# A routed expert layer in 36 tiles in place of 39, eight of them shared by two experts

### What does this kernel compute?

```python
x = x + attention(_layernorm(x), Wq, bq, Wk, bk, Wv, bv, Wo, bo)
x_flat = _layernorm(x).reshape(-1, 128)
w, ind = jax.lax.top_k(x_flat @ Wr, 2)
w = softmax(w)
# for each expert e, weighted by w where e was chosen and 0 elsewhere:
h = gelu(x_flat @ W1[e] + b1[e], approximate=False)     # 128 -> 512
out += c[e][:, None] * (h @ W2[e] + b2[e])              # 512 -> 128
```

### Which lines change?

The expert stage has 12 early tiles as before, then 8 mixed tiles, then 16 late tiles of one expert. A mixed tile holds two halves of 128 rows, each with its own expert, weights and bias. `up` and the gelu of a mixed tile run once for each half; its loads are two transposes and two row loads. The table is made for both kinds (29 steps in place of 20). Tiles 0 to 23 are unrolled and two loop turns of six follow. Before the expert loop, `up` of tile 0 and of tile 1 are put between the last products of the attention stage, and only two expert numbers are loaded ahead of them. `ys` has six buffers, indexed by `c % EU`. Four banks (`ps_part`) hold the residual for the last sum, 0 to 3 in place of 0, 1, 4 and 5, and two of their copies are made at tiles 20 and 21.

```diff
-TILES = (TOK * TOPK + E * (TR - 1)) // TR
+EARLY, EARLY_BATCHES = 12, 12
+HALVES = (TOK * TOPK + E * (P - 1)) // P
+LATE = (TOK * TOPK // P - E) // 2 - EARLY
+MIXED = -(-(HALVES - 2 * (EARLY + LATE)) // 2)
+TILES = EARLY + MIXED + LATE
...
-        ys = sb("ys", [P, 3, RA, C], F32)
+        ys = sb("ys", [P, EXPERT_UNROLL, RA, C], F32)
...
-        ps_part = [bank[n][:, :] for n in (0, 1, 4, 5)]
+        ps_part = [bank[n][:, :] for n in range(4)]
...
+            for part, at, until in (("mixed", MIXED_AT, LATE_AT), ("late", LATE_AT, TURNS_AT)):
+                got = {**(got or {}), **(prepare(part, 0) or {})}
+                for c in range(at, until):
+                    step(0, c, got)
             with eng.Fori(0, EXPERT_TURNS) as i:
...
+                if is_mixed(i, c):
+                    for a in range(2):
+                        half = slice(a * P, (a + 1) * P)
+                        sp.dma_start_transpose(xtT[:, c % EU, :, half], slots_h[bass.ds(r[a], P), 0:2 * C]
+                                               ).then_inc(ld_xt[c % EU], 16)
+                        sp.dma_start(xm[:, c % EU, a], slots[bass.ds(r[a], P), C:ROW]).then_inc(ld_xm[c % EU], 16)
+                    return
...
                 for k in range(HC):
-                    hi, lo = (w_parts[:, part, 0, bass.ds(e, 1), k * P:(k + 1) * P] for part in range(2))
-                    nc.tensor.matmul(ps_h[c % 2][k], hi, xh, start=True, stop=False)
-                    nc.tensor.matmul(ps_h[c % 2][k], hi, xl, start=False, stop=False)
-                    mm = nc.tensor.matmul(ps_h[c % 2][k], lo, xh, start=False, stop=True)
+                    for cols, w in halves:
+                        xh, xl = (xtT[:, c % EU, part, cols] for part in range(2))
+                        hi, lo = (w_parts[:, part, 0, bass.ds(w, 1), k * P:(k + 1) * P] for part in range(2))
+                        ps = ps_h[c % 2][k][:, cols]
+                        nc.tensor.matmul(ps, hi, xh, start=True, stop=False)
+                        nc.tensor.matmul(ps, hi, xl, start=False, stop=False)
+                        mm = nc.tensor.matmul(ps, lo, xh, start=False, stop=True)
...
+            transpose_prob(0, B - 1)
+            attend(0, B - 1)
+            transpose_xn2(0, B - 2)
+            logits(0, B - 2)
             pe.wait_ge(early, EARLY_STEPS)
-            head = experts(pe, "head", 0)
+            head = dict(enumerate(load_registers(pe, head_experts[:, 0:2], E - 1)))
             up(0, 0, head[0])
+            positions(0, B - 2)
             up(0, 1, head[1])
-            step(0, B + 2)
+            transpose_xn2(0, B - 1)
+            logits(0, B - 1)
+            head.update(enumerate(load_registers(pe, head_experts[:, 2:EXPERT_HEAD], E - 1), 2))
+            positions(0, B - 1)
...
                 for k in range(HC):
-                    op = nc.scalar.activation(hid[:, c % 2, k, :], ps_h[c % 2][k], ACT.Gelu,
-                                              bias=b1c[:, bass.ds(e, 1), k], scale=1.0 / (XS * WS))
+                    for cols, w in halves:
+                        op = nc.scalar.activation(hid[:, c % 2, k, cols], ps_h[c % 2][k][:, cols], ACT.Gelu,
+                                                  bias=b1c[:, bass.ds(w, 1), k], scale=1.0 / (XS * WS))
...
-                if not isinstance(i, int) or c >= 3:
-                    act.wait_ge(st_y[(c - 3) % EU], 16 * RA * (i + (c - 3) // EU + 1))
+                if not isinstance(i, int) or c >= EU:
+                    act.wait_ge(st_y[c % EU], 16 * RA * (i + c // EU))
...
-                if isinstance(i, int) and c in (TILES - 2, TILES - 1, TILES, TILES + 1):
+                if isinstance(i, int) and c in (LATE_AT, LATE_AT + 1):
+                    part(c - LATE_AT)
+                if isinstance(i, int) and c in (TILES, TILES + 1):
                     part(c - TILES + 2)
```

More of the change, by code:

```diff
@@ L34 @@
 REGION = TOK + TR
-TILES = (TOK * TOPK + E * (TR - 1)) // TR
[L36 to L39, removed]
+EARLY, EARLY_BATCHES = 12, 12
[3 more added lines that the diff above has]
+TILES = EARLY + MIXED + LATE
+MIXED_AT, LATE_AT = EARLY, EARLY + MIXED
+SPARE = 2 * TILES - TOK * TOPK // P
+PADS = (E + SPARE) // 2
+TABLE = TILES
+SLOT_ROWS = E * REGION + SPARE * P
 Y_ROWS = TOK * TOPK + PADS * TR
@@ L61 @@
 EXPERT_UNROLL, EXPERT_HEAD = 6, 12
-EARLY, EARLY_BATCHES = 12, 12
+assert LATE == 2 * MIXED and TILES % EXPERT_UNROLL == 0
 assert EARLY <= (EARLY_BATCHES * SEQ * TOPK - E * (TR - 1)) // TR and EARLY == EXPERT_HEAD
-EXPERT_TURNS = (TILES - 1 - EXPERT_HEAD) // EXPERT_UNROLL
+EXPERT_TURNS = (TILES - LATE_AT) // EXPERT_UNROLL
+TURNS_AT = TILES - EXPERT_TURNS * EXPERT_UNROLL
 def block_kernel(nc, x, wqk, wvT, wo, bcol, bv, bo, wr, w1, b1, w2, b2, cf, cb, out):
@@ L76, in block_kernel @@
         slots = nc.dram_tensor("slots", (SLOT_ROWS, ROW), F32, kind="Internal").ap()
-        pads = nc.dram_tensor("pads", (E * TR, ROW), F32, kind="Internal").ap()
+        pads = nc.dram_tensor("pads", (E * P, ROW), F32, kind="Internal").ap()
         ybuf = nc.dram_tensor("ybuf", (Y_ROWS, C), F32, kind="Internal").ap()
@@ L174, in block_kernel @@
         minus_used = sb("minus_used", [P, E + 1], F32)
[L175 to L184, removed]
+        pairs_i = sb("pairs_i", [P, E], I32)
+        pairs_left = sb("pairs_left", [P, E], F32)
+        pair_begins = sb("pair_begins", [P, E], F32)
+        pairs_capped = sb("pairs_capped", [P, E], F32)
+        minus_late = sb("minus_late", [P, E], F32)
+        minus_pairs = sb("minus_pairs", [P, E + 1], F32)
+        halves_left = sb("halves_left", [P, E], F32)
+        table_step = sb("table_step", [P, 2, E], F32)
+        table_ends = sb("table_ends", [P, 2, E], F32)
+        minus_halves = sb("minus_halves", [1, 1], F32)
+        past = sb("past", [P, 2, LATE, E], F32)
+        pastn = sb("pastn", [P, 2, LATE, E], F32)
+        expf = sb("expf", [P, 2, LATE], F32)
+        donef = sb("donef", [P, 2, LATE], F32)
+        first_row = sb("first_row", [1, 2, LATE], F32)
+        late_at = sb("late_at", [1, 2, LATE], F32)
+        tile_expert = sb("tile_expert", [P, EARLY + LATE], F32)
+        half_expert = sb("half_expert", [P, 2 * MIXED], F32)
+        late_experts = sb("late_experts", [1, 2, LATE], I32)
+        late_rows = sb("late_rows", [1, 2, LATE], I32)
         ahead_rows = sb("ahead_rows", [1, GROUPS - 1], I32)
@@ L366, in expert_steps, with is_mixed, loads_landed @@
                 step(0, c, got)
+            for part, at, until in (("mixed", MIXED_AT, LATE_AT), ("late", LATE_AT, TURNS_AT)):
+                got = {**(got or {}), **(prepare(part, 0) or {})}
+                for c in range(at, until):
+                    step(0, c, got)
             with eng.Fori(0, EXPERT_TURNS) as i:
                 got = prepare("turn", i)
-                for c in range(EXPERT_HEAD, EXPERT_HEAD + EU):
+                for c in range(TURNS_AT, TURNS_AT + EU):
                     step(i, c, got)
             got = prepare("tail", 0)
-            for c in range(EXPERT_HEAD + EXPERT_TURNS * EU, TILES + 2):
+            for c in range(TILES, TILES + 2):
                 step(0, c, got)
+        def is_mixed(i, c):
+            return isinstance(i, int) and MIXED_AT <= c < LATE_AT
+        def loads_landed(i, c):
+            twice = [d for d in range(MIXED_AT, LATE_AT) if d % EU == c % EU and (d <= c or not isinstance(i, int))]
+            return 16 * (i + c // EU + 1 + len(twice))
         def load_registers(eng, cells, most, least=0):
@@ L381, in experts @@
         def experts(eng, part, i):
[L383 to L388, removed]
+            if part == "head":
+                return dict(enumerate(load_registers(eng, head_experts[:], E - 1)))
+            eng.wait_ge(tab, TAB_STEPS)
+            if part == "mixed":
+                halves = load_registers(eng, late_experts[:, 1, :], E - 1)
+                return {MIXED_AT + n: (halves[2 * n], halves[2 * n + 1]) for n in range(MIXED)}
+            first, at, many = {"late": (LATE_AT, 0, TURNS_AT - LATE_AT),
+                               "turn": (TURNS_AT - 2, EU * i + TURNS_AT - LATE_AT - 2, EU + 2),
+                               "tail": (TILES - 2, LATE - 2, 2)}[part]
+            return {first + n: e for n, e in enumerate(load_registers(eng, late_experts[:, 0, bass.ds(at, many)], E - 1))}
         def held(eng, value):
@@ L402, in block_kernel @@
         LOOP_WEIGHTS = 3
-        EARLY_STEPS, TAB_STEPS = 15, 20
+        EARLY_STEPS, TAB_STEPS = 15, 29
         block = ctx.enter_context(nc.Block())
@@ L467, in _ @@
                 sp.wait_ge(scat[par], 16 * NT * TOPK * (B // 2))
-            with sp.Fori(0, EXPERT_TURNS) as i:
[L469 to L473, removed]
+            halves = load_registers(sp, late_rows[:, 1, :], SLOT_ROWS - P)
+            for n in range(MIXED):
+                load_tile(0, MIXED_AT + n, halves[2 * n:2 * n + 2])
```

(118 more changed lines are left out.)

28 lines of the change are left out of this document (9 added, 19 removed).

### Where does the old version spend its time?

How to read it: one execution, slowest core, us unless ns; L and a number is a source line. 1 busy time by engine, 2 the same in 40 slices (tenths; PEclk the granted TensorE clock), 3 DMA queues, 4 the chain that set the end, 5 groups by cost and what they waited for, 6 DMA issues and landing times.

```text
span 266.5 us, 8358 instructions
## 1 busy us (share of the span) xinstructions
PE 217.5 (82%) x2130; PEld 189.0 (71%) x2131; DVE 230.3 (86%) x979; ACT 171.7 (64%) x521; POOL 174.3 (65%) x172
## 2 busy tenths in 40 slices
PE   7597887888889898954949999999999999999400
PEld 2476676777777787834629999898998998999300
DVE  4889999999999999999389999988787887887782
ACT  3223876787878787854176776786776676777530
POOL 7523146777777777777645787778777777777540
PEclk9959999999999999985668999999999999999965
DMA  7999901111111111114526545446453343329687
GB/s 198 316 362 297 264 25 41 34 42 42 51 41 41 41 41 41 46 50 100 116 52 186 102 97 109 105 93 113 84 109 90 82 108 81 90 74 352 218 244 229
DMA packets 50761, 32.02 MB, mean 120 GB/s; under 512 B 35401, under 2 KB 43986, under 8 KB 50610
## 3 DMA queue, kind: packets, MB, share of 16 engines
q1 hardware_dynamic: 41536, 20.04, 30.6%
q0 software_dynamic: 4544, 9.48, 11.2%
q10 hardware_dynamic: 4658, 2.23, 2.9%
HBM read 13.00 MB, written 14.70 MB: 104 GB/s over the span
## 4 chain that ended last, share of the span: by engine, by line
PE 56%; DVE 26%; issue 6%; DMA 5%; ACT 3%; POOL 1%; SPq 1%; POOLq 1%; ACTq 0%; DVEq 0%
PE bank L677 7%; PE bank L679 7%; PE bank L678 7%; PE bank L702 6%; PE bank L701 6%; PE bank L703 6%; PE bank L528 5%; DVE nmax L803 3%; DVE x_sb L818 3%; ACT hid L1394 2%; DMA x_sb<-x 2%; DVE st L752 2%; PE bank L544 2%; DVE rope_a L788 2%; DVE topi L856 2%
## 5 line engine op out<-in xcount | busy, mean ns | idle before, releaser
L1497 POOL DMA_INDIRECT ybuf<-ys,dest x78 | 85.5, 1097 | 29.5 <-issue 21.6
L1464 POOL DMA_INDIRECT slots<-rows,slot x64 | 65.8, 1029 | 30.4 <-issue 16.9
L1394 ACT ACTIVATE hid<-bank,b1c 128x256 f32<-128x256 f32 x156 | 61.0, 475 | 28.6 <-PE bank L679 25.0
L702 PE MATMUL bank<-whl,hhl 128*128 x312 | 58.2, 221 | 0.0
L703 PE MATMUL bank<-whl,hhl 128*128 x312 | 57.9, 221 | 0.0
L701 PE MATMUL bank<-whl,hhl 128*128 x312 | 57.9, 221 | 0.0
L1205 DVE SCALAR_TENSOR_TENSOR hhl<-hid,hhl 128x1024 f16<-128x1024 f32 x39 | 47.8, 1225 | 1.3
L677 PE MATMUL bank<-xtT,whl 128*128 128x256 f16 x156 | 44.3, 284 | 4.5 <-ACT hid L1394 3.1
L678 PE MATMUL bank<-xtT,whl 128*128 128x256 f16 x156 | 44.3, 284 | 0.0
L679 PE MATMUL bank<-xtT,whl 128*128 128x256 f16 x156 | 44.3, 284 | 0.0
L1203 DVE TENSOR_SCALAR hhl<-hid 128x1024 f16<-128x1024 f32 x39 | 28.2, 723 | 12.8 <-ACT hid L1394 12.7
(11 more groups left out here) (168 smaller groups left out, 492.4 us busy)
## 6 DMA issues: line engine op xcount, KB each, us to landing
wf<-w SPq DMA_DIRECT2D x1, 2048.0 KB, 9.8
wf<-ybuf SPq DMA_DIRECT2D x4, 512.0 KB, 5.8
wf<-ybuf SPq DMA_DIRECT2D x8, 256.0 KB, 3.8
out<-x_sb ACTq DMA_DIRECT2D x8, 256.0 KB, 2.6
ybuf<-ys,dest POOLq DMA_INDIRECT x78, 2.6
pads<-padt SPq DMA_DIRECT2D x1, 1064.0 KB, 9.5
slots<-pads SPq DMA_DIRECT2D x8, 133.0 KB
slots<-rows,slot POOLq DMA_INDIRECT x64, 2.4
```

What stands on the lines that cost most here:

```text
L702: nc.tensor.matmul(ps, hh, lo, start=False, stop=False)
L1394: op = nc.scalar.activation(hid[:, c % 2, k, :], ps_h[c % 2][k], ACT.Gelu, bias=b1c[:, bass.ds(e, 1), k], scale=1.0 / (XS * WS))
L1464: nc.gpsimd.indirect_dma_start(slots, bass.IndirectOffsetOnAxis(slot[:, par, a, k:k + 1], 0), rows[:, par, a, :], None).then_inc(scat[par] ...
L1497: nc.gpsimd.indirect_dma_start(ybuf, bass.IndirectOffsetOnAxis(dest[:, c % EU, a:a + 1], 0), ys[:, c % 3, a, :], None).then_inc(st_y[c % E ...
```

### How fast was the old version?

| what | value |
|---|---|
| median of 3 runs | 268.45 us (267.18 to 275.52) |
| profiled execution | 268.79 us, span 266.5 us |
| PE busy | 217.5 us (82%) |
| VectorE busy | 230.3 us (86%) |
| ScalarE busy | 171.7 us (64%) |
| GpSimd busy | 174.3 us (65%) |
| chain that ended last | PE 56%, DVE 26%, issue 6%, DMA 5%, ACT 3% |

### What was expected?

The prediction took the expert stage to be bound by TensorE, back to back at full clock. Its terms, -8.3 + 0.3 + 1 + 1 - 2 - 0.5, summed to -8.5 us, giving 260 us (256 to 264.5).

### What happened to the run time?

Change in run time: +6.0%.

The changed kernel takes 285.07 us (median of 4 runs, 283.41 to 286.15) against 268.68 us for the kernel before; the ratio is 1.060, with a 95% interval of 1.056 to 1.065. It is some 16 us slower. The profiled execution took 285.97 us, with a span of 284.1 us (266.5 us before).

The account below looks back on a forecast made before the run.

Parts of the forecast that it names:

- Three tiles fewer take away 8.3 us: Expert stage: each one-expert tile takes 2.77 us of TensorE on the chain that ended last, so three fewer save 8.3 us.
- A mixed tile's first layer is 24 pieces at 0.056 us each, 0.3 us more over eight tiles: Mixed tiles on TensorE: 24 pieces of 128 columns take 1.35 us, not 1.31 us, adding 0.3 us over eight tiles.
- ScalarE near its limit, 1 us: Mixed tiles: eight gelus take about 2.2 us and the tile 2.8 to 2.9 us with hand-over; 1 us added.
- The table and the register loads, 1 us: VectorE's longer table and loading 16 expert numbers ahead of the mixed tiles add about 1 us.
- The head, 2 us earlier: Before the expert loop: first expert product can start near 124.3, not 126.53, bringing all that follows forward by 2 us.
- The end, 0.5 us shorter: Six result buffers and the moved copies give perhaps 0.5 us.
- The strongest way to the other side: Mixed-tile loads: half transposes cost SyncE as much as whole ones, ScalarE's hand-over 0.7 us a tile; time stays 268 us.

### Why was the prediction wrong?

The prediction was 260 us (256 to 264.5), with a chance of 0.80 for faster by over 2%. The kernel went from 268.7 to 285.1 us.

**Main cause.** The eight mixed tiles (two halves of 128 rows, each of another expert) take 4.4 us of TensorE each where 2.8 us were counted, because each half has weights of its own, whose addresses are worked out from a register in TensorE's own instruction stream: 34 such instructions in a tile, not 17. With the second half put on the first half's weights, so that the addresses are shared, and nothing else changed, the kernel took 278.2 us, 1.032 times the kernel before, and was then held up by the mixed tiles' loads. With one transpose a tile in place of two as well, it took 271.1 us, 1.002 times the kernel before that ran beside it (269.8 us), where the changed kernel took 285.1 us, 1.060 times (268.7 us): by the ratios 15.8 us came back with no matmul taken away. **Second cause.** The results are read back only behind the last scatter; with most of those reads let go early (from other data, of the same size) the changed kernel took 276.1 us, 1.025 times the one before, 9.5 us less by the ratios. With both undone at once it took 261.3 us, 3.3% below the kernel before (270.4 us beside it).

Point by point:

- *Three tiles fewer take away 8.3 us.* This holds. A step of a one-expert tile is 2.76 us before and after, so three steps are 8.3 us. The kernel with both causes removed is 9.2 us faster than the one before; the other terms, the shorter head above all, are in that number too.
- *A mixed tile's first layer is 24 pieces at 0.056 us each, 0.3 us more over eight tiles.* This is the step that failed. The pace was read from the second layer of one-expert tiles, at 26 matmuls in 1.46 us, and taken to hold for any matmul of that shape. There, half of the matmuls reuse addresses already worked out, and each first layer, with matmuls of 256 columns 0.11 us apart, leaves 0.16 us for each address instruction and lets the queue run ahead. In a mixed tile every three matmuls bring two address instructions and nothing slower stands between. A weight load behind one starts 0.11 to 0.13 us after its forerunner, so three matmuls take 0.25 us and not 0.17 us; over a whole step it is 0.14 us for each of the 34. This slowed both layers, and the sum had no term for the second, whose matmuls were the same in number and shape. The eight steps took 35.5 us; with addresses shared and one transpose they took 22.6 us, 2.8 us each, so the pace of 0.056 us is right once the queue keeps up. Two further steps, still with second layers of mixed tiles, lost 1.7 us more.
- *ScalarE near its limit, 1 us.* The durations were right: 2.2 us were counted for eight gelus of 128 columns and 2.17 us measured. With both held-up queues relieved, at 2.79 us a step, ScalarE ran without a gap and kept TensorE's pace; what it and the 24 pieces cost together in these steps is 0.03 us a tile.
- *The table and the register loads, 1 us.* About right up to the mixed tiles: the ten steps from the third tile to the first mixed one took 30.9 us in place of 30.0. The loads ahead of the first loop turn then held TensorE 1.8 us, against 0.7 us between turns; in the kernel before, the first entry held it 0.3 us. Why it costs more here stays open.
- *The head, 2 us earlier.* Right and a little short: with that order alone put into the kernel before, the time was 0.989 times that of the kernel before, 2.9 us less, and the way from the last residual of the attention stage to the third tile fell from 15.7 to 13.1 us.
- *The end, 0.5 us shorter.* Wrong, and of the wrong sign. The prediction looked at buffers and bank copies and not at when the reads of the results are let go. It grew by 12 us. By a count made from the reference's routing, 20 whole pairs of 128-row halves are left behind the early tiles (2, 1, 2, 1, 2, 5, 3, 4 for experts 0 to 7). The late tiles have 16 places, which experts 0 to 6 fill exactly, and expert 7's four pairs go into the mixed tiles, ahead of them. In the order before, expert 7 came last, and as it is never the lower of a token's two experts, all lower results were complete ahead of its tiles and could be read behind them. Now expert 6 comes last, the table puts the due point at tile 36 of 36, and the reads start at 262.9 us in place of 237.6 us. That late reads cost about 10 us was shown by the run that read early; some 2 us of the growth are left in it (17.5 us from the last matmul to the end, against 15.7 us before) and stay open. That the order of experts is what made them late is argued from the count and the table.
- *The strongest way to the other side: a half-size transpose costs SyncE as much as a whole one, 268 us.* Its cost was right (1.17 us for 128 rows, 1.19 us for 256), but it was not what bound: with one transpose a tile alone the kernel took 288.0 us, no better. TensorE was slower still and hid it. Only with TensorE's addresses shared does it show: 278.2 us with two transposes, 271.1 us with one. There TensorE waited 3.1 us for loads, and behind the longest wait ran one step at a granted clock of 0.61, in 4.43 us. The price of over 8 us was near this 7 us, but by luck in part: the 0.7 us a tile that was named for it makes 5.6 us over eight tiles.

The Trainium skill (Perfetto Trace Analysis, Sequencer Loop) says that an engine's sequencer pushes engine instructions into a queue and starts executing control instructions in microcode. If the address instructions are such control instructions, which no run here shows, they would be hidden as long as the queue holds work and show once it is empty. The traces fit this: the same 46 ns instructions, 17 a tile, are hidden at 2.77 us a tile, and 34 a tile are not.

The mixed stretch was easy to misread. In the stretch from 175 to 190 us, before and then after (stretch, its length, then each engine's busy time and instructions):

```profile
175.00:190.00 15.00, 14.47 (x197) 13.45 (x195) 12.23 (x31) 10.59 (x31) 11.04 (x12) 1.00 0.58 105
```

```profile
175.00:190.00 15.00, 14.96 (x172) 11.61 (x170) 9.16 (x21) 9.00 (x33) 8.24 (x8) 1.00 0.34 69
```

PE's busy time rises while it does fewer and narrower matmuls: in the trace each of 128 columns lasts 0.22 us, the modelled durations overlap, and they cover gaps between starts of up to that length. The weight loads, 13.45 us before and 11.61 us after, show that TensorE gets less to do. The Trainium skill (Perfetto Trace Analysis, Identifying the Most-Contended Engine) advises to judge how close TensorE is to its limit by the rate of arithmetic reached and by the busy share of its weight loads, and not by that of its matmuls. The traces agree: in this stretch the weight loads' share fell from 90% to 77%, while that of the matmuls rose from 96% to 100%.

### What carries over to other kernels?

Before a tile is cut into parts that each pick their weights by a register, count the register instructions on the engine's queue for each matmul, not only the matmuls: a pace measured where addresses are reused does not hold where they are not. Small transposes are counted by the piece as well, at the issuing queue. And when work is reordered or spills from one class of tiles into another, work out anew which tile comes last for each reader that waits: here 10 us of read-back that had been hidden came into the open.

### What was not expected of the hardware?

- A weight load with an address instruction ahead of it started 0.11 to 0.13 us behind the last instruction, though the address instruction itself is recorded at 46 ns; the one without that came next followed it by 0.01 us. Two such in three matmuls of 128 columns bring the pace from 0.17 to 0.25 us. The pace of whole steps gives 0.14 us for each address instruction, with 34 and with 26 of them.
- A DMA transpose of 128 rows by 256 two-byte columns held SyncE's queue for 1.17 us, one of 256 rows for 1.19 us.
- ScalarE ran eight activations of 128x128 and two scalings back to back in 2.79 us, with two biases by register in them: there the per-half addressing did not show.
